# Four hidden banks in turn from the first expert slot, and the second expert's second half ahead of the gate weights' transposes

### What does this kernel compute?

```python
x = x + _L0_xattn_ref(_layernorm(x), ctx_768, Wq, Wk, Wv, Wo)     # scores are normalised over (q, k) per batch
x = x + _L0_ffn_ref(_layernorm(x), gate_w, gate_b, sw1, ...)
...
# _L0_ffn_ref
shared_out = _swiglu(x @ sw1 + sb1) @ sw2 + sb2            # a, b = halves; silu(a) * b
probs = softmax(x @ gate_w + gate_b)
cw = sum(one_hot(top2_idx) * top2_probs)                   # gate weight of each token and expert
hr = einsum('bsd,edf->ebsf', x, rw1) + rb1
out_e = einsum('ebsf,efd->ebsd', _swiglu(hr), rw2) + rb2
return shared_out + einsum('ebsd,bse->bsd', out_e, cw)
```

### Which lines change?

Slots 0 to 3 took three banks in turn, later ones four in another order; now bank `(2n + half) % 4` serves every slot. `CW_B` moves from bank 3 to bank 4, which is `OUT_B`. The wait for the second scaling leaves `hidden(4, 0)` and stands ahead of `down(0)`, the first to accumulate into that bank. In slot 1 the second hidden half goes ahead of the gate weights' transposes. In slot 2 `spread_cw(1)` stands between the hidden halves (it stood at the end of slot 1), and `attend(1)` behind the second half (it stood between them).

```diff
--- before.py
+++ after.py
@@ -186,16 +186,14 @@
 
 
 
-        CW_B, OUT_B, PROB, LATE = bank[3], bank[4], bank[5:7], bank[7]
+        CW_B, OUT_B, PROB, LATE = bank[4], bank[4], bank[5:7], bank[7]
         TOKENS = LATE
         TILE_BANKS = [LATE, *PROB, OUT_B]
-        FOUR_BANKS_FROM, TOKENS_AT = 4, 7
+        TOKENS_AT = 7
 
         def hid(n, half):
 
-            if n < FOUR_BANKS_FROM:
-                return bank[(2 * n + half) % 3]
-            return bank[((3, 0), (2, 1))[half][(n - FOUR_BANKS_FROM) % 2]]
+            return bank[(2 * n + half) % 4]
 
         def early(c):
             return bank[3:5] if c == 1 else PROB
@@ -1119,17 +1117,13 @@
                 n = NX * c + e
                 dst = hid(n, half)
                 cols = slice(half * FF, (half + 1) * FF)
-                if n < FOUR_BANKS_FROM:
-                    if half == 0 and n >= 2:
+                if n == 1 and half == 1:
+                    pe.wait_ge(prob_sb, CB + 1)
+                if n >= 2:
+                    if half == 0:
+                        pe.wait_ge(silu_sb, n - 1)
+                    else:
                         pe.wait_ge(act_sb, n - 1)
-                    if half == 1 and n >= 1:
-                        pe.wait_ge(silu_sb, n)
-                elif half == 0:
-                    if n == FOUR_BANKS_FROM:
-                        pe.wait_ge(scaled_sb, BY_PRODUCT)
-                    pe.wait_ge(silu_sb, n - 1)
-                else:
-                    pe.wait_ge(act_sb, n - 1)
                 mm(dst[:, :], w1_head[:, e, cols], x2_head[:, c, :], True, False)
                 mm(dst[:, :], w1_head[:, e, cols], x2_rest[:, c, :], False, False)
                 mm(dst[:, :], w1_rest[:, e, cols], x2_head[:, c, :], False, True).then_inc((a_ps, b_ps)[half], 1)
@@ -1155,6 +1149,7 @@
                     mm(OUT_B[:, :], b2_parts[:, :], cw_t[:, :], False, False)
                 if n == 0:
                     pe.wait_ge(w2_in, 32)
+                    pe.wait_ge(scaled_sb, BY_PRODUCT)
                 first, final = e == 0, n in (NX * (c + 1) - 1, LAST - STRAIGHT)
                 if n in DIVIDED:
                     pe.wait_ge(w2_rest_sb, 1)
@@ -1262,14 +1257,16 @@
                     pe.wait_ge(w1_rest_sb[group_of(e)], 1)
                 run(n, 0)
                 hidden(c, e, 0)
+                run(n, 1)
                 if n == 2:
-                    attend(1)
-                run(n, 1)
-                if n == 1:
-                    transpose_cw(0)
+                    spread_cw(1)
                 if n == LAST:
                     down(n - 2)
                 hidden(c, e, 1)
+                if n == 1:
+                    transpose_cw(0)
+                if n == 2:
+                    attend(1)
                 if n == 0:
                     pe.wait_ge(u_ready, u_count(2, 1))
                     pe.wait_ge(v_ready, 3)
@@ -1283,8 +1280,6 @@
                 if n < LAST:
                     for m in downs_in(n):
                         down(m)
-                if e == 1 and by_product(c, e):
-                    spread_cw(e)
                 run(n, 4)
             to_tokens(C - 1)
             straight_down(LAST - 1)
```

### What does the profiler show before the change?

The page is one execution under the profiler, slowest core; times in us unless marked ns, Lnnn a source line. Parts: engine busy times, 40 slices in busy tenths (PEclk is TensorE's granted clock), DMA queues, the critical chain, the costliest instruction groups (busy, mean ns, idle before and its releaser), DMA issues.

```text
span 133.4 us, 2135 instructions
## 1 busy us (share of the span) xinstructions
PE 127.5 (96%) x632; PEld 96.7 (72%) x632; DVE 107.6 (81%) x313; ACT 84.8 (64%) x165; POOL 23.9 (18%) x41
## 2 busy tenths in 40 slices
PE   7899999889999999999999999999999999999992
PEld 7677796858577776686788676598677667788871
DVE  1497788696997989999759997699697879989872
ACT  1557978996265389947653299956633987647250
POOL 7184154057700020602100020001200000000000
PEclk9999999999999999999999999999999999999999
DMA  3999400002910000098000002087000207910022
GB/s 107 304 331 269 149 7 0 0 2 86 337 59 0 0 0 2 10 296 328 0 5 0 0 0 79 18 292 332 2 0 0 79 5 182 403 44 5 0 79 79
DMA packets 8828, 12.97 MB, mean 97 GB/s; under 512 B 1321, under 2 KB 6994, under 8 KB 8306
## 3 DMA queue, kind: packets, MB, share of 16 engines
q1 hardware_dynamic: 8242, 12.62, 28.1%
q10 hardware_dynamic: 576, 0.23, 0.6%
HBM read 11.73 MB, written 1.11 MB: 96 GB/s over the span
## 4 chain that ended last, share of the span: by engine, by line
PE 61%; issue 15%; DVE 9%; ACT 7%; POOL 6%; DVEq 0%; POOLq 0%; ACTq 0%
PE bank L998 55%; ACT prob L508 3%; POOL w_rest L434 3%; POOL ln_rstd L419 2%; PE bank L1062 1%; PE bank L1014 1%; ACT L553 1%; PE bank L1113 1%; PE bank L1090 1%; DVE x L902 1%; ACT act_head L580 1%; PE bank L1181 1%; DVE g_beats L824 1%; DVE g_rank L827 1%; ACT silu L588 1%
## 5 line engine op out<-in xcount | busy, mean ns | idle before, releaser
L588 ACT ACTIVATE silu<-bank,b_cols 128x512 f32<-128x512 f32 (+1 forms) x37 | 24.8, 676 | 23.7 <-PE bank L998 23.2
L998 PE MATMUL bank<-x_head,w_head 128*128 128x512 f32 x72 | 33.7, 468 | 0.3 <-issue 0.3
L998 PE MATMUL bank<-x_head,w_rest 128*128 128x512 f32 x72 | 28.5, 395 | 0.0
L998 PE MATMUL bank<-x_rest,w_head 128*128 128x512 f32 x72 | 28.5, 395 | 0.0
L881 DVE SCALAR_TENSOR_TENSOR act<-bank,b_cols,silu 128x512 f32<-128x512 f32 (+1 forms) x34 | 24.9, 734 | 1.3 <-DVE silu L873 0.3
L873 DVE TENSOR_TENSOR silu<-silu,cw_all 128x512 f32<-128x512 f32 (+1 forms) x28 | 18.6, 668 | 3.3 <-ACT silu L588 2.6
L998 PE MATMUL bank<-act,w_sb 128*128 128x512 f32 x38 | 19.4, 592 | 0.0
L998 PEld LDWEIGHTS bank<-x_head,w_head 128*128 128x128 f32 x72 | 13.6, 189 | 5.3 <-issue 2.7
L998 PEld LDWEIGHTS bank<-x_rest,w_head 128*128 128x128 f32 x72 | 13.6, 189 | 3.9 <-issue 1.9
L998 PEld LDWEIGHTS bank<-x_head,w_rest 128*128 128x128 f32 x72 | 13.5, 188 | 3.3
L890 DVE TENSOR_TENSOR act_rest<-act,act_head 128x512 fp32r<-128x512 f32 x15 | 10.0, 685 | 4.1 <-ACT silu L588 2.0
(11 more groups left out here) (130 smaller groups left out, 219.4 us busy)
## 6 DMA issues: line engine op xcount, KB each, us to landing
cw_all<-cw_dram SPq DMA_DIRECT2D x4, 1024.0 KB, 7.0
cw_all<-cw_dram SPq DMA_DIRECT2D x4, 512.0 KB, 5.0
cw_all<-cw_dram SPq DMA_DIRECT2D x6, 256.0 KB, 3.7
x_sb<-in_x_dram SPq DMA_DIRECT2D x4, 256.0 KB, 4.2
w_sb<-in_L_ffn_rw_dram SPq DMA_DIRECT2D x1, 1024.0 KB, 7.4
ctx_sb<-in_ctx_dram SPq DMA_DIRECT2D x4, 192.0 KB, 4.2
out_dram<-x SPq DMA_DIRECT2D x3, 256.0 KB, 2.1
w_sb<-in_L_ffn_rw_dram SPq DMA_DIRECT2D x1, 512.0 KB, 7.1
```

Source lines behind the costliest of these rows:

```text
L588: scalar.activation(silu[:, k, cols], hid(n, 0)[:, cols], ACT.Silu, bias=b1_cols[:, 0, e:e + 1]).then_inc(silu_sb, 1)
L998: return pe.matmul(dst, lhs, rhs, start=start, stop=stop, skip_group_check=True)
```

### How fast was the old version?

| what | value |
|---|---|
| time, median of 3 runs | 135.35 us (135.25 to 135.39) |
| the profiled execution's own time | 135.15 us |
| its span on the core | 133.4 us |
| TensorE matmul busy | 127.5 us, 96% of the span |
| VectorE busy | 107.6 us, 81% |
| ScalarE busy | 84.8 us, 64% |
| TensorE matmul busy from 60 to 100 us | 39.52 of 40.00 us |
| TensorE matmul busy from 45 to 60 us | 14.92 of 15.00 us |
| granted TensorE clock, all stretches from 18 to 133 us | 1.00 |

### What happened to the run time?

The kernel now needs 0.81% more time.

The kernel before took 135.35 us, the changed one 136.27 us (medians of 17 runs each). The ratio is 1.0081, with a 95% interval of 1.0056 to 1.0106: slower by 0.6 to 1.1%. The ratios leave out slow runs (138.76 us of the kernel before, 138.18 us in the first experiment) but count two runs of the changed kernel at 137.92 and 137.94 us, with a granted clock of 0.987; the ratio of the two medians is 1.0068. The profiled execution of the changed kernel took 136.27 us, with a span of 134.5 us. Lines of the changed kernel lie two to five above those of before, so the matmul helper is L996 in place of L998 and the scaling of slots 1 and 2 is L868 in place of L870.

A forecast was written before the change was run, and what follows sets the result against it. The prediction took TensorE to bound the kernel from the expert slots on. It summed 135.35 + 0.85 for the down projection - 0.1 for later gaps = 136.1 us, with a range of 135.5 to 136.5.

The forecast's parts named there:

- The end of the wait doesn't move: Slots 1 to 3: attend(1) stays at about 30.3 us, VectorE's residual at 32.43, and the second scaling still ends at 35.69.
- The work done sooner turns into waiting: End of slot 3: TensorE gets there some 0.8 us sooner and stands ahead of down(0), which inherits the wait.
- The price is one down projection: Slot 4 on: down(0) begins at about 35.8 us, hidden(4, 0) comes after it, and everything moves back by 0.85 us.
- A little is given back later: Later gaps of TensorE give back no more than 0.1 or 0.2 us; 0.1 us was taken off.
- The way to a faster kernel that the prediction named: attend(1) and second scaling move up 0.44 us, later stretches absorb the added down projection: about 134.9 us; faster: chance 0.09.

The follow-up runs named there:

- the first experiment: The kernel before with one line added, so that down(0) also waits for the second scaling; banks and order as before: median 136.55 us, ratio 1.0067 (1.0047 to 1.0087).

### Why was the prediction right, and where a term was off?

The main cause of the loss is one wait. The gate weights' matmul product moved from a hidden bank to the bank of the down projections, and with it the wait for VectorE's second scaling moved from the first hidden half of slot 4 to `down(0)`, the first down projection, one matmul group earlier in TensorE's list. Adding that wait alone to the kernel before made it slower by a ratio of 1.0067 (1.0047 to 1.0087); the whole change came to 1.0081 (1.0056 to 1.0106). In the traces the last group of matmuls began 0.91 us later with the wait alone and 0.93 with the whole change. Moments below are in us after the start of slot 0, in one trace of each kernel.

**The end of the wait doesn't move: right, to 0.05 us.** The forecast was that filling the gap of 0.44 us ahead of the gate weights' transposes brings nothing, since the attention of chunk 1 waits for ScalarE's copies of the probabilities, and VectorE's residual, statistics and second scaling follow the attention in order. In the traces the attention begins at 6.16 before and 6.21 after, and the second scaling ends at 11.55 and 11.60. The 0.05 is there because the half put into the gap a little more than fills it: the transposes start at 3.77 in place of 3.67. With the attention put back between the halves of slot 2 it still began at 6.22, after a wait of 0.67 us for those copies, and the time was 136.31 us.

**The work done sooner turns into waiting: right in kind.** TensorE was to reach the end of slot 3 some 0.8 us sooner; it was 0.65 us (10.36 before, 34.06 - 24.35 = 9.71 after). That size doesn't matter to the time, since it only lengthens the wait, which became 1.8 us: with the attention put back, the end of slot 3 came at 10.41 and the wait was 1.13 us, and `down(0)` still started at 11.70, against 11.69.

**The price is one down projection: right, to 0.02 us.** `down(0)` had been done inside the time in which `hidden(4, 0)` waited; now it comes between the end of that wait and `hidden(4, 0)`. The forecast put 0.85 us on this, from the distance of a later down projection to the next matmul. The second matmul of `hidden(4, 0)` starts at 12.86 in place of 11.95 (36.09 - 24.14), 0.91 later. Of that, 0.04 is the later end of the wait (`down(0)` starts at 11.69, where `hidden(4, 0)` had started at 11.65), and 0.87 the projection: from its start to that matmul it is 1.17 us (36.04 to 37.21), of which the first matmul of `hidden(4, 0)` had taken 0.30 (35.79 to 36.09).

**A little is given back later: this step failed.** The prediction took off 0.1 us for later gaps. Nothing came back: 0.91 us at slot 4 is 0.93 us at the last group of matmuls. With the wait alone 0.86 us at slot 4 became 0.91, and with the attention put back 0.92 became 0.97. From 45 to 100 us TensorE was as busy as before (14.92 of 15 and 39.51 of 40 us). 135.35 + 0.91 is 136.26, and 136.27 was measured; 136.1 was forecast, 0.17 too low, by the 0.06 at slot 4 and the 0.1 that wasn't given back. The measured times alone hardly tell the forecast's 0.75 us of loss from 0.92, as the interval of the ratio reaches from 0.76 to 1.43 us; that nothing came back is read from the traces, one of each kernel.

**The way to a faster kernel that the prediction named** was the attention moving up by 0.44 us and later stretches swallowing the projection. Neither happened. What did make the changed kernel faster is another thing: with `down(0)` moved behind the second half of slot 4, and its wait with it, the first half of slot 4 and the scores of chunk 2 filled the 1.8 us, and the kernel took 134.59 us, a ratio of 0.9941 (0.9920 to 0.9961) to the kernel before. So the new order and the four banks were usable together, and the place of the wait in the list was the fault. What each of the two brings by itself was not measured.

The Trainium skill, Perfetto Trace Analysis, section Optimizing Tensor Performance (Matmuls), advises that independent matmul groups rotate through different PSUM banks (the banks that matmuls write to), so that one is emptied while the next is computed. The traces here bear this out only together with the list's order. With the four banks and the attention back between the halves of slot 2, slot 3 was done at 10.41, no sooner than before (10.36); with the attention behind the second half it was done at 9.71. And the time still grew by 0.9 us, because the gate weights' product had made room for the fourth bank by sharing the bank of the down projections. The Trainium skill, Perfetto Trace Analysis, section Identifying Performance Opportunities (Optimization Strategy), tells to find the gaps of the engine that one is optimizing and the semaphore behind each. Here the gap that the change closed was 0.44 us, and closing it was worth nothing as long as the wait for VectorE stood ahead of `down(0)`, since that wait ended no sooner (11.60 against 11.55).

### What carries over to other kernels?

When a buffer is moved, its wait moves too: ask which instruction of the in-order list now carries it, and what stands behind that. Where an engine has to wait until a moment that it can't move, all that it can do should stand ahead of the waiting instruction: a matmul that nobody needs soon (here a down projection) belongs behind the wait, and a producer for other engines (a hidden half, the scores) ahead of it. And before a gap is closed, look for the next wait on the same chain: if its end doesn't move, the gap only changes its place.

### What did the runs show of the hardware?

TensorE stood for 1.82 us at `down(0)`, and the granted clock of the stretch from 33 to 37 us was still 1.00, the 2.4 GHz level; the matmuls behind it started 0.24 us apart (37.21 and 37.45), those before the wait 0.23 (33.60 and 33.83). So no part of the loss is a slower clock.

A down projection holds TensorE for less time than its records last. Its two records last 1.02 to 1.10 us together, but counted from start to start it took 0.85 us in the kernel before (39.23 to 40.08) and 0.87 us ahead of `hidden(4, 0)` in the changed one (36.04 to 37.21 is 1.17 us, of which the first matmul of `hidden(4, 0)` takes 0.30). With `down(0)` moved behind the second half of slot 4 it took 0.85 us: from 37.20 to 38.29 is 1.09 us, and the matmul of the biases that lies in between (`cw_t,b_parts`) takes 0.24 us, as in the changed kernel from 40.11 to 40.35.
